# Expert weights by DMA into a ring, one load per tile, in place of an SBUF copy

### What is the reference?

```python
def _L0_conv_ref(x, w_qkv, w_out, b_out):       # 8 heads, attention along each row of 24
    qkv = einsum('bchw,oc->bohw', x, w_qkv)      # x is (4, 128, 24, 24), f32
    ...
    attn = softmax(einsum('bhxid,bhxjd->bhxij', q, k) * SCALE, axis=-1)
    out = einsum('bhxij,bhxjd->bhxid', attn, v)
    return einsum('bchw,oc->bohw', out, w_out) + b_out[None, :, None, None]

def _L0_ffn_ref(x, W_gate, W1, W2):             # 2304 tokens, D 128, H 256, E 16 experts
    probs = softmax(xf @ W_gate, axis=-1)
    top_g, top_i = top_k(probs, 2)
    gates = zeros((T, E)).at[arange(T)[:, None], top_i].set(top_g)
    for W1e, W2e, ge in experts:
        y = y + ge[:, None] * (gelu(xf @ W1e) @ W2e)
    return y

x = x + _L0_conv_ref(_ln_c(x), L0_conv_w_qkv, L0_conv_w_out, L0_conv_b_out)
t = _to_tokens(x)
t = t + _L0_ffn_ref(_ln_t(t), L0_ffn_W_gate, L0_ffn_W1, L0_ffn_W2)
x = _from_tokens(t, x)
```

### What was edited?

The copy of all weights in SBUF and its DMA go. SP loads each tile's weights (128 rows of 2 KB) from HBM at an address from the table, beside the tile's rows, into a ring of eight; the first four tiles' weights are issued in turns with their rows. A slot is loaded again once PE has worked out the outputs of the tile that held it. DVE's copy and its register load for the weights' address go. PE waits on one semaphore for each slot, and waits in every tile from the third on for DVE to have taken the output of two tiles before.

```diff
--- before.py
+++ after.py
@@ -49,7 +49,8 @@
 RA = E + RW
 NT = (TOPK * TOK + E * (TS - 1)) // TS
 XB = 8
-WB = 4
+WB = XB
+WA = 4
 HEAD = NT % XB
 LOOPS = NT // XB - 1
 E2 = 2 * E
@@ -84,7 +85,6 @@
         wout_sb = sb("wout_sb", [P, C])
         bo = sb("bo", [P, 1])
         wg = sb("wg", [P, E])
-        w_sb = sb("w_sb", [P, E, WCOLS])
         id_rows = sb("id_rows", [P, TLC])
         wgc, ident = id_rows[:, 0:E], id_rows[:, E:]
         pj_rows = sb("pj_rows", [P, TLC])
@@ -224,7 +224,6 @@
         s_wout = sem("s_wout")
         s_wg = sem("s_wg")
         s_bo = sem("s_bo")
-        s_wl = sem("s_wl")
         s_pre = sem("s_pre")
         s_wgc = sem("s_wgc")
         s_wtp = sem("s_wtp")
@@ -270,7 +269,7 @@
         s_g = sem("s_g")
         s_is1 = sem("s_is1")
         s_ret = sem("s_ret")
-        s_we = sem("s_we")
+        s_we = [sem(f"s_we{i}") for i in range(WB)]
         s_yp = sem("s_yp")
         s_y = sem("s_y")
         s_ysc = [sem(f"s_ysc{i}") for i in range(XB)]
@@ -321,11 +320,10 @@
             sp.wait_ge(s_xin[2], 16)
             sp.dma_start(slots.rearrange("(e p) w -> p e w", e=E)[0:TS, :, :],
                          pad_rows[:, :].unsqueeze(1).broadcast_to([P, E, RW])).then_inc(s_pre, 16)
-            sp.dma_start(w_sb[:, :, :], w12.rearrange("e d n -> d e n")).then_inc(s_wl, 16)
 
 
             early = -(-(TOPK * DONE[NCH - 1] * P - E * (TS - 1)) // TS)
-            sp.wait_ge(s_tab, 1)
+            sp.wait_ge(s_tab, 2)
             sp.wait_ge(s_scat[0], 16 * TOPK * DONE[NCH - 1])
 
             def load(off, i, j):
@@ -336,9 +334,22 @@
                     rowoff[0:1, bass.ds(t, n)], engines=(sp.engine,), min_val=0, max_val=E * CAP - TS,
                     skip_runtime_bounds_check_because=IN_RANGE)[1]
 
-            for j0 in range(0, XB, 4):
-                for j, off in enumerate(offsets(j0, 4)):
-                    load(off, 0, j0 + j)
+            def experts(t, n):
+                return nc.values_load_multi_w_load_instructions(
+                    woff[0:1, bass.ds(t, n)], engines=(sp.engine,), min_val=0, max_val=(E - 1) * P,
+                    skip_runtime_bounds_check_because=IN_RANGE)[1]
+
+            w_rows = w12.rearrange("e d n -> (e d) n")
+
+            def weights(off, i, j):
+                sp.dma_start(we[j % WB][:, :], w_rows[bass.DynSlice(off, P), :]).then_inc(s_we[j % WB], 16)
+
+            rows, ws = offsets(0, WA), experts(0, WA)
+            for j in range(WA):
+                load(rows[j], 0, j)
+                weights(ws[j], 0, j)
+            for j, off in enumerate(offsets(WA, XB - WA)):
+                load(off, 0, WA + j)
 
             def reload(i, j, off):
                 t = i * XB + j
@@ -348,11 +359,23 @@
                 sp.wait_ge(s_ret, t + 1)
                 load(off, i, j)
 
-            for j, off in enumerate(offsets(XB, HEAD)):
-                reload(0, j, off)
+            rows, ws = offsets(XB, HEAD), experts(WA, HEAD)
+            for j in range(HEAD):
+                reload(0, j, rows[j])
+                weights(ws[j], 0, j + WA)
+
+            for j, off in enumerate(experts(HEAD + WA, XB - HEAD - WA)):
+                weights(off, 0, HEAD + WA + j)
             with sp.Fori(0, LOOPS) as i:
-                for j, off in enumerate(offsets(i * XB + HEAD + XB, XB)):
-                    reload(i, HEAD + j, off)
+                rows, ws = offsets(i * XB + HEAD + XB, XB), experts(i * XB + XB, XB)
+                for j in range(XB):
+                    reload(i, HEAD + j, rows[j])
+                    sp.wait_ge(s_yp, i * XB + j + 1)
+                    weights(ws[j], i, XB + j)
+            for j, off in enumerate(experts(XB * (LOOPS + 1), NT - XB * (LOOPS + 1))):
+                t = XB * (LOOPS + 1) + j
+                sp.wait_ge(s_yp, t - WB + 1)
+                weights(off, 0, t)
 
             for b in range(XB):
                 sp.wait_ge(s_ysc[b], 16 * len(range(b, NT, XB)))
@@ -799,22 +822,14 @@
 
             dve.wait_ge(s_tabp, 1)
             v.tensor_copy(rowoff, TAB[:, 0:NT]).then_inc(s_tab, 1)
-            v.tensor_scalar(woff, TAB[:, NT:2 * NT], float(WCOLS), None, ALU.mult).then_inc(s_tab, 1)
+            v.tensor_scalar(woff, TAB[:, NT:2 * NT], float(P), None, ALU.mult).then_inc(s_tab, 1)
             v.tensor_copy(ecol[:, :], TAB[:, NT:2 * NT]).then_inc(s_tab, 1)
             v.tensor_scalar(skip[:, :], TAB[:, 2 * NT:], iota_p[:, 0:1], float(SKIP), ALU.is_gt,
                             ALU.mult).then_inc(s_tab, 1)
             dve.wait_ge(s_tab, 4)
 
-            w_flat = w_sb[:, :, :].rearrange("p e n -> p (e n)")
-
-            def expert_offset(t):
-                return nc.values_load_multi_w_load_instructions(
-                    woff[0:1, bass.ds(t, 1)], engines=(dve.engine,), min_val=0, max_val=(E - 1) * WCOLS,
-                    skip_runtime_bounds_check_because=IN_RANGE)[1][0]
-
             def ahead(i, j):
                 b, t = j % XB, i * XB + j
-                v.tensor_copy(we[j % WB][:, :], w_flat[:, bass.ds(expert_offset(t), WCOLS)]).then_inc(s_we, 1)
                 dve.wait_ge(s_ld[b], used(i, j))
                 if j >= XB:
                     dve.wait_ge(s_ysc[b], used(i, j - XB))
@@ -838,7 +853,6 @@
                 if not isinstance(i, int) or j + 3 < NT:
                     ahead(i, j + 3)
 
-            dve.wait_ge(s_wl, 16)
             for j in range(3):
                 ahead(0, j)
             tiles(dve, tile)
@@ -1032,7 +1046,7 @@
                 nc.tensor.transpose(bank(j % 2, TS), xq[j % 2][:, :], ident).then_inc(s_trx, 1)
 
             def hidden(i, j):
-                pe.wait_ge(s_we, i * XB + j + 1)
+                pe.wait_ge(s_we[j % WB], used(i, j))
                 pe.wait_ge(s_xT, i * XB + j + 1)
                 for f in range(NHALF):
                     last = mm(ps[:, (2 + j % 2) * 512 + f * TS:(2 + j % 2) * 512 + (f + 1) * TS],
@@ -1040,8 +1054,8 @@
                 last.then_inc(s_h, 1)
 
             def outputs(i, j):
-                if isinstance(i, int) and j == NT - 1:
-                    pe.wait_ge(s_y, NT - 2)
+                if j > 1:
+                    pe.wait_ge(s_y, i * XB + j - 1)
                 pe.wait_ge(s_g, i * XB + j + 1)
                 for f in range(NHALF):
                     last = mm(bank(6 + j % 2, C), hT[j % 2][:, f, :],
```

### What did one profiled run look like?

How to read it: one execution, slowest core, us unless ns; L and a number is a source line. 1 busy time by engine, 2 the same in 40 slices (tenths; PEclk the granted TensorE clock), 3 DMA queues, 4 the chain that set the end, 5 groups by cost and what they waited for, 6 DMA issues and landing times.

```text
span 190.5 us, 5771 instructions
## 1 busy us (share of the span) xinstructions
PE 135.4 (71%) x1882; PEld 104.7 (55%) x1882; DVE 138.0 (72%) x531; ACT 105.4 (55%) x283; POOL 98.2 (52%) x122
## 2 busy tenths in 40 slices
PE   6595879797877677523598888888888888920432
PEld 2363548575756566412496667766677677810321
DVE  5105769998988996374568989989899899910783
ACT  2356748695959545250477776767767677600000
POOL 4292000132748777777736667766676667770000
PEclk9859999999999966555589999999999999995555
DMA  6599960000111111111632333232321321003934
GB/s 180 171 188 273 387 237 3 7 14 18 61 32 47 48 62 47 44 53 48 169 88 88 90 102 89 77 99 77 91 81 51 93 74 43 2 0 132 313 116 186
DMA packets 18517, 18.97 MB, mean 100 GB/s; under 512 B 2974, under 2 KB 14242, under 8 KB 18496
## 3 DMA queue, kind: packets, MB, share of 16 engines
q1 hardware_dynamic: 15136, 13.71, 26.0%
q0 software_dynamic: 2784, 4.84, 7.4%
q10 hardware_dynamic: 576, 0.14, 0.3%
HBM read 11.57 MB, written 8.09 MB: 103 GB/s over the span
## 4 chain that ended last, share of the span: by engine, by line
DVE 22%; PE 22%; issue 19%; ACT 12%; DVEq 8%; DMA 8%; POOL 5%; SPq 1%; POOLq 1%; ACTq 0%
DVEq L811 6%; DVE is L823 5%; ACT km L476 5%; POOL slots L416 5%; PE ps L948 5%; DMA yk<-y_rows 4%; DVE we L817 3%; DVE y_sb L833 3%; PE ps L892 3%; PE ps L928 3%; DVE ret L828 2%; DVE gate L826 2%; ACT junk L513 2%; PE ps L900 2%; PE ps L886 2%
## 5 line engine op out<-in xcount | busy, mean ns | idle before, releaser
L433 POOL DMA_INDIRECT y_rows<-y_sb,ret x51 | 50.6, 991 | 26.2 <-issue 19.9
L416 POOL DMA_INDIRECT slots<-trow,dest x36 | 35.3, 981 | 20.0 <-issue 10.1
L1038 PE MATMUL ps<-xT,we 128*128 128x128 f32 x204 | 37.2, 307 | 9.1 <-DVE we L817 9.0
L1038 PEld LDWEIGHTS ps<-xT,we 128*128 128x128 f32 x204 | 27.9, 198 | 19.7 <-DVE we L817 19.5
L1047 PE MATMUL ps<-we,hT 128*128 128x128 f32 x204 | 31.6, 279 | 0.1
L817 DVE COPY we<-w_sb 128x512 f32 x51 | 27.7, 543 | 5.2 <-issue 2.2
L549 ACT ACTIVATE xq<-xs 128x128 f32<-128x128 f32 x51 | 24.7, 484 | 8.2 <-DMA xs<-slots 8.2
L1047 PEld LDWEIGHTS ps<-we,hT 128*128 128x128 f32 x204 | 27.3, 195 | 0.3 <-issue 0.3
L558 ACT ACTIVATE hT<-ps 128x256 f32<-128x256 f32 x51 | 19.5, 383 | 13.4 <-PE ps L1038 12.7
L833 DVE TENSOR_SCALAR y_sb<-ps,gate 128x128 f32<-128x128 f32 x51 | 17.4, 342 | 4.0 <-PE ps L1047 2.9
L554 ACT ACTIVATE xT<-ps 128x128 f32<-128x128 f32 x51 | 14.1, 277 | 8.8 <-PE ps L1032 8.6
(11 more groups left out here) (151 smaller groups left out, 250.6 us busy)
## 6 DMA issues: line engine op xcount, KB each, us to landing
w_sb<-in_w SPq DMA_DIRECT2D x1, 4096.0 KB, 19.9
xs<-slots SPq DMA_DIRECT2D x51, 67.0 KB, 1.9
yk<-y_rows SPq DMA_DIRECT2D x4, 512.0 KB, 6.2
out_x<-x_sb SPq DMA_DIRECT2D x4, 288.0 KB, 2.1
slots<-pad_rows SPq DMA_DIRECT2D x1, 1072.0 KB, 9.7
y_rows<-y_sb,ret POOLq DMA_INDIRECT x51, 2.6
x_sb<-in_x SPq DMA_DIRECT2D x2, 288.0 KB, 3.9
x_sb<-in_x SPq DMA_DIRECT2D x1, 576.0 KB, 5.8
```

The costliest lines, as they stand in the source:

```text
L416: g.indirect_dma_start(out=slots[:, :], out_offset=bass.IndirectOffsetOnAxis(ap=dest[:, b, j:j + 1], axis=0), in_=trow[:, b, E:RA], in_off ...
L433: g.indirect_dma_start(out=y_rows[:, :], out_offset=bass.IndirectOffsetOnAxis(ap=ret[b][:, 0:1], axis=0), in_=y_sb[b][:, :], in_offset=Non ...
L1038: last = mm(ps[:, (2 + j % 2) * 512 + f * TS:(2 + j % 2) * 512 + (f + 1) * TS], we[j % WB][:, f * P:(f + 1) * P], xT[j % 2][:, :], start=T ...
```

### How fast was the old version?

| | |
|---|---|
| time, median of 3 runs | 196.37 us (195.34 to 197.06) |
| the profiled execution: its own time | 192.37 us |
| the profiled execution: span | 190.5 us |
| busy | PE 135.4, DVE 138.0, ACT 105.4, POOL 98.2 us |
| the weight copy, L817 DVE, x51 | 27.7 us busy, mean 543 ns |
| the output scatters, L433 POOL, x51 | 50.6 us busy, mean 991 ns |
| `w_sb<-in_w`, SP, x1 | 4096 KB, 19.9 us to landing |
| `xs<-slots`, SP, x51 | 67 KB each, 1.9 us to landing |

### Did it help?

Run time went up by 4.4%.

The change made the kernel slower: 205.02 us, the median of 10 runs (204.44 to 205.98), against 196.4 us before (195.21 to 197.58). The ratio is 1.044, with a 95% interval of 1.041 to 1.048. The forecast was 191.0 us. Some executions of either kernel are a few per cent slower than its others: the ratios here leave them out and the medians of the experiments do not, so the two need not agree exactly.

A forecast was written before the change was run, and what follows sets the result against it. The prediction took DVE to set the 1.46 us tile pace before, and POOL (1.29 us) and SP (1.25 to 1.35) after, at 1.33 us for each tile. 196.4 - 6.5 + 1 = 191 us, range 187.5 to 197.

The forecast's parts named there:

- DVE's copy sets the pace of the kernel before, and that POOL is next at 1.29 us for each tile: Expert tiles: DVE sets the 1.46 us pace; without its 0.57 us copy and 0.31 us register load, POOL follows at 1.29.
- SP needs 1.25 to 1.35 us for each tile: SP in the expert tiles: two loads about 0.5 us apart and two addresses (four cost 0.50 us), as much as POOL.
- the stage would then run at 1.33 us for each tile, with SP level with POOL: Expert stage: 1.33 us for each tile, 50 x 0.13 = 6.5 us gained.
- the DMA engines can take 387 KB for each tile: DMA in the expert tiles: 0.47 us for each tile plus 0.71 for 256 KB more; the 1.18 us still fits.
- the start loses 1 us: Start: about 1 us lost to four more addresses before the first load and weight loads between the first row loads.
- The other side named in the forecast: Expert tiles: 387 KB each saturate DMA or SP's queue, 1.55 us a tile, about 202 us; slower by over 1%: 0.14.
- the 4 MB load during the attention: Before the expert stage: the load that vanishes ran beside the attention and bounded nothing.

### Why was the prediction wrong?

The main cause of the slower time: SP, the engine whose queue issues the loads and which only issued the row loads before, became the engine that sets the pace. For each turn of eight tiles it now issues 16 loads and reads 16 addresses into registers, and that takes 13.24 to 13.65 us, 1.66 to 1.71 us for each tile. The copy on DVE that it replaced had held the kernel at 1.46 us for each tile. With the weights loaded from rows fixed when the kernel is built, so that SP reads no weight addresses and all bytes are still moved, the time fell from 205.0 to 192.9 us (from 1.044 to 0.978 of the kernel before, each beside it on one chip) and a turn to 11.3 us. With an eighth of the weight bytes and all of SP's instructions it stayed at 203.2 us (1.035) and 13.4 us for a turn.

Point by point:

**That DVE's copy sets the pace of the kernel before, and that POOL is next at 1.29 us for each tile: right.** With the copy and its address read left out and PE reading fixed weights from SBUF, the kernel took 189.0 us (3.2% less than before by the ratio), and POOL's scatters stood 1.29 us apart. The reading behind it was sound: in the first 45 of the 51 tiles POOL started 0.85 to 0.88 us after DVE's result, although it had been idle for 0.34 us or more by then, which is the mark of an engine that follows.

**That SP needs 1.25 to 1.35 us for each tile: wrong, and this is the step that failed.** The forecast had two issues of about 0.5 us and two addresses at 0.125 us each, the last taken from one row of 0.50 us for four addresses at the start. The changed kernel shows 9.1 us for eight pairs of issues, 1.14 us for each tile with the waits and register moves between them, where 1.0 to 1.1 was forecast; 3.34 to 3.74 us for 16 address reads, 0.42 to 0.47 us for each tile where 0.25 was forecast; and 0.8 us for the rest of the turn, 0.10 us for each tile, where nothing was forecast. The sum is 1.66 to 1.71 us. The better price stood in the trace of before and was not used: SP's address reads from 95 us on, that is in its loop (duration in ns, min/median/max), are

```profile
L335 SPq TENSOR_LOAD <-offs_i x5: 1678/1801/1843, 96.7 to 145.1; - x5
```

They read eight addresses each, in 1.68 to 1.84 us or 0.21 to 0.23 us for one address. The row of 0.50 us is the read of the first four row addresses ahead of the loop; the first four expert addresses took 0.88 us in the changed kernel, and the reads of four inside the loop, where they were tried, 0.87 us each. Going by 0.22 us, two reads and two issues of 0.54 us come to 1.52 us, already more than the 1.46 us to be beaten, before the waits and the turn's own cost. The Trainium skill, "Runtime: NRT & Kernel Launch", section "Instruction fetch mechanics", has such a register load at "~200 ns/register" even in bulk, for words in HBM; here the table lies in SBUF, and the traces agree in the loop with 0.21 to 0.26 us, but not for the first four row addresses, at 0.13 us each.

**That the stage would then run at 1.33 us for each tile, with SP level with POOL: wrong with the step above.** SP's reads of eight addresses cost 1.68 to 1.84 us before, too, but a turn took 11.9 us and SP had only 8 row loads of about 0.54 us beside them, so that it had time left. With 8 more loads and 8 more addresses in each turn it had none. The forecast put SP within a few hundredths of POOL, from terms that left out its waits and its loop end, so any miss in them went straight into the pace.

**That the DMA engines can take 387 KB for each tile: right for this pace.** Their busy share in the changed kernel was 0.70 and 0.81 in two windows of 20 us, against a forecast of 1.18 us for each tile, which is 0.70 of the 1.69 us measured. With the weight addresses fixed the same bytes ran at a share of 0.91 and 287 GB/s. Bytes were the second item. By the ratios, taking seven eighths of the weight bytes away was worth 0.9% with the addresses read (1.044 to 1.035) and 0.1% without (0.978 to 0.977), neither clear of the noise. Between the two profiles with the addresses read it was 3.9 us: SP began its last turn at 164.15 us with all bytes and at 164.41 with an eighth, and the last output scatter came at 187.31 and 183.37. The weight loads issued from about 160 us on landed after 3.7 us in the median with all bytes and after 1.8 with an eighth, and with all bytes TensorE ran at half its clock for 6.3 us of that end, where it kept its full clock with an eighth. How much each of the two added was not tried apart.

**That the start loses 1 us: too little.** From SP's first address read to the first output scatter it was 8.85 and 9.04 us in two profiles of the kernel before and 10.87 us after, so about 1.9 us.

**The other side named in the forecast:** a slower kernel was put at 202 us, from saturated DMA engines or SP's queue. The second half of that is what happened, for SP's instructions and not for the loads in flight, and the chance of 0.14 for a slower kernel was low.

**Where the gain went.** Freeing DVE was worth 3.2% by itself, and 8.6 to 9.1 us of the expert stage (64.5 us from first to last output scatter in place of 73.07 and 73.6). In the changed kernel SP took more than that back: the stage takes 84.25 us in its profile, 10.6 to 11.2 us more than before. With the 1.9 us of the start that is above the 8.6 us between the medians; but the profiled execution was itself 3.2 us above its kernel's median, so the stage of a usual one is probably shorter, which no profile shows. In five profiles without the 4 MB load during the attention SP's first read came at 90.2 to 92.2 us, in three with it at 89.0, 94.0 and 94.5 us. Whether the front gained a little by its absence is left open: two profiles of the kernel before already lie 5.5 us apart there, at mean granted clocks of 0.85 and 0.86.

The ring of eight could not make up for it. It is a store for stretches in which the supply is behind; here the supply was slower on average. No run has a ring of another size. Halving the gaps, by reading the addresses in fours, gave 207.1 us and no gain.

### What carries over to other kernels?

Before work is moved to an idle engine, add up that engine's whole instruction stream for one turn of the loop, address reads, waits and loop ends among it, from rows of the steady loop and not from its first pass. A weight load at an address known only at run time cost SP an issue of about 0.5 us and an address read of 0.21 to 0.26 us, for each tile, and a turn took as long with 32 KB for each load as with 256. A deeper ring can hide a late load, but by the same sum (not tried here) not a queue that issues slower than the tiles are used.

### What did the hardware show beyond what was expected?

Reading addresses from SBUF into SP's registers costs 0.21 to 0.26 us each in the loop, whether four are read (0.86 to 1.02 us) or eight (1.67 to 2.03 us), but some reads ahead of it are far cheaper. The chain of the run with an eighth of the bytes shows reads ahead of the loop:

```profile
91.78 0.51 SPq L333
92.32 0.88 SPq L338
...
97.42 0.34 SPq L333
...
99.84 0.67 SPq L333
100.54 0.68 SPq L338
```

The first and third read the first and the second four row addresses; the second reads four expert addresses, the last two three addresses each. The two cheap ones are the only reads of four words that begin at a multiple of four words of the table (`rowoff` has 51 words, `woff` begins behind them, and the loop reads from word 11 and 59 on in steps of eight). Whether that is the reason was not tried; if so, a table laid out in fours would make the reads cheaper.

TensorE paid for its waits a second time. In the changed kernel it stood idle for 3.53 us until weights landed at 113.85 us; then the four matmuls by W1 of a tile took 0.85 to 1.22 us, and 0.45 us from 120 us on. In the window in question and the one behind it (PEclk, the share of full clock that was granted, is the third number from the end) the rows are

```profile
112.00:119.80 7.80, 5.95 (x27) 5.74 (x28) 1.64 (x8) 2.46 (x7) 2.38 (x3) 0.57 0.90 261
119.80:124.00 4.20, 4.20 (x37) 4.08 (x35) 3.28 (x16) 3.42 (x12) 2.65 (x4) 0.99 0.63 209
```

From 113.85 to 119.80 us the granted clock was 0.50, the lower of its two levels (1.2 of 2.4 GHz), and then the upper one. The same followed an idle stretch of 2.98 us that ended at 167.87 us (0.50 until 174.2), but not one of 2.42 us that ended at 154.55 (1.00 from there on).
